# Placing the weighted sums and the row-maximum transposes of a fused attention loop elsewhere in TensorE's order

### What does this kernel compute?

```python
h = unfold(x, 7, 7, 3, 3, 3, 3) @ W.T + b            # (16, 720, 128)
h = h + attention_with_rotary(layernorm(h))          # 8 heads of 16 channels
t = layernorm(h)
q, k, v = t @ Wq + bq, t @ Wk + bk, t @ Wv + bv      # 8 heads again
scores = einsum('bqhd,bkhd->bhqk', q, k) / sqrt(16)
o = einsum('bhqk,bkhd->bqhd', softmax(scores), v) @ Wo + bo
r = layernorm(t + o) * ln1_g + ln1_b
probs = softmax(r @ gate_W + gate_b)                 # one expert for each token
out = (gelu(r @ W1[e] + b1[e]) @ W2[e] + b2[e]) * max(probs)
return h + out
```

### What does the change do?

Two things are changed. TensorE's weighted sums of the step before are issued after the step's second score (and the maximum tile that follows it), ahead of the first place of the chain pieces, and not after its fourth score. The transposes of a finished head's row maxima, on TensorE, and their copies on ScalarE are issued two steps after the step of the head's last maximum tile, and not one step after it. The order of the ring's uses follows `heads_in`.

```diff
@@ -117,6 +117,7 @@
 AHEAD = (0, 0, 1, 0, 1, 1, 1, 0)
+ROW_LAG = 2
 MAX_STEPS = ((0, 10), (1, 9))
@@ -156,11 +157,11 @@
 def heads_in(u, s):
 
-    if s == 0 and u == 0:
+    if u == 0 and s < ROW_LAG:
         return 0, range(0)
-    if s == 0:
-        return u, heads_of(*next_max(u - 1, STEPS - 1))
-    return u + 1, heads_of(*next_max(u, s - 1))
+    if s < ROW_LAG:
+        return u, heads_of(*next_max(u - 1, STEPS + s - ROW_LAG))
+    return u + 1, heads_of(*next_max(u, s - ROW_LAG))
@@ -855,9 +856,9 @@
                         for n in more[j:j + 1]:
                             maxima(u + 1, n)
                         if j == 1:
+                            if (u, s) != (0, 0):
+                                weighted(*((u, s - 1) if s else (u - 1, STEPS - 1)))
                             chain_steps(u, s, 0)
-                    if (u, s) != (0, 0):
-                        weighted(*((u, s - 1) if s else (u - 1, STEPS - 1)))
                     for n in more[GH:]:
                         maxima(u + 1, n)
                     for j in heads if s else ():
```

### What did one profiled run look like?

How to read it: one execution, slowest core, us unless ns; L and a number is a source line. 1 busy time by engine, 2 the same in 40 slices (tenths; PEclk the granted TensorE clock), 3 DMA queues, 4 the chain that set the end, 5 groups by cost and what they waited for, 6 DMA issues and landing times.

```text
span 533.1 us, 9525 instructions; the slowest of 8 cores (525.2 to 533.1 us)
## 1 busy us (share of the span) xinstructions
PE 465.2 (87%) x3026; PEld 314.0 (59%) x3026; DVE 320.8 (60%) x694; ACT 282.9 (53%) x684; POOL 140.6 (26%) x265
## 2 busy tenths in 40 slices
PE   3999999999999799999899998999998588862993
PEld 1899999998655344454344454444444136752983
DVE  2685509187689388577595774986774014562462
ACT  4401100101466767778766878777668465741451
POOL 3031100201524312234112334122213202443353
PEclk9999999999999999999999999999999787996898
DMA  7861601133000133300334002339200510016010
GB/s 188 266 200 61 204 1 46 30 73 67 1 1 2 28 73 72 117 0 10 72 70 138 1 1 42 75 63 214 100 1 11 129 40 5 22 42 163 16 34 24
DMA packets 22883, 36.01 MB, mean 68 GB/s; under 512 B 6092, under 2 KB 17260, under 8 KB 22738
## 3 DMA queue, kind: packets, MB, share of 16 engines
q1 hardware_dynamic: 21426, 32.31, 24.3%
q0 software_dynamic: 1408, 3.09, 2.0%
HBM read 23.45 MB, written 6.30 MB: 56 GB/s over the span
## 4 chain that ended last, share of the span: by engine, by line
PE 62%; DVE 10%; issue 9%; ACT 7%; POOL 4%; DMA 3%; ACTq 2%; DVEq 1%; POOLq 0%; another core or an unknown queue 0%; SPq 0%
PE ring L595 25%; PE O L595 20%; PE CV L595 16%; DVE rm L1130 5%; ACT P L931 3%; ACTq L1007 2%; DMA raw<-x 1%; POOL out L1460 1%; POOL sorted_rows L1452 1%; ACT stack_second L923 1%; POOL rmp L1372 1%; PE CV L763 1%; DMA sorted_rows<-tok_rows,slots 1%; DMA tile_rows<-sorted_rows 1%; POOL rm L1376 1%
## 5 line engine op out<-in xcount | busy, mean ns | idle before, releaser
L1130 DVE TENSOR_REDUCE rm<-ring 120x1 f32<-120x360 f32 x384 | 184.5, 526 | 70.1 <-PE ring L595 65.6
L931 ACT ACTIVATE P<-ring 120x360 f32<-120x360 f32 x384 | 153.1, 475 | 56.0 <-PE ring L595 47.7
L595 PE MATMUL ring<-stack_second 96*120 96x360 bf16 (+1 forms) x384 | 99.1, 336 | 9.8 <-ACT P L931 6.7
L595 PE MATMUL ring<-big 96*120 96x360 bf16 (+1 forms) x384 | 98.8, 327 | 3.3 <-ACT P L931 2.2
L595 PEld LDWEIGHTS ring<-stack_second 96*120 96x120 bf16 (+1 forms) x384 | 47.9, 134 | 60.7 <-issue 29.3
L595 PEld LDWEIGHTS ring<-big 96*120 96x120 bf16 (+1 forms) x384 | 48.6, 132 | 41.2 <-issue 20.9
L595 PE MATMUL O<-x_parts,wch 128*128 128x360 f32 x196 | 60.4, 371 | 0.0
L1372 POOL CAST rmp<-rm 120x6 bf16<-120x6 f32 x96 | 20.2, 210 | 145.8 <-DVE rm L1139 114.8
L595 PE MATMUL CV<-x_parts,wch 128*128 128x360 f32 x196 | 52.9, 346 | 0.0
L595 PE MATMUL O<-P,v_second 120*32 120x360 f32 x384 | 40.7, 497 | 2.0 <-ACT P L931 2.0
L963 ACT ACTIVATE P<-ring,b 128x120 f32<-128x120 f32 x104 | 29.0, 362 | 25.1 <-PE ring L595 20.4
(11 more groups left out here) (146 smaller groups left out, 555.9 us busy)
## 6 DMA issues: line engine op xcount, KB each, us to landing
raw<-x SPq DMA_DIRECT2D x8, 594.0 KB, 4.9
big<-parts SPq DMA_DIRECT2D x96, 45.0 KB, 2.1
stack_second<-parts SPq DMA_DIRECT2D x96, 45.0 KB, 2.1
w<-c_w SPq DMA_DIRECT2D x16, 256.0 KB, 5.1
sorted_rows<-c_empty SPq DMA_DIRECT2D x2, 1572.2 KB, 17.5
tile_rows<-sorted_rows SPq DMA_DIRECT2D x4, 483.8 KB, 7.1
raw<-x SPq DMA_DIRECT2D x3, 540.0 KB, 3.7
big<-w_conv SPq DMA_DIRECT2D x2, 640.0 KB, 9.2
```

What stands on the lines that cost most here:

```text
L595: return nc.tensor.matmul(out_ap, lhsT, rhs, start=start, stop=stop, skip_group_check=True, **kw)
L931: nc.scalar.activation(P[n % NP][:, j % 2, :], half(use)[0:KB, :], ACT.Exp, scale=SCALE).then_inc(read[slot(use)], 1)
L1130: nc.vector.tensor_reduce(rm[u % 2][:, n // 2, n % 2:n % 2 + 1], half(use)[0:KB, :], AX.X, ALU.max).then_inc(read[slot(use)], 1)
```

### How fast was the old version?

| | before |
|---|---|
| median of the executions | 534.32 us |
| the profiled execution's own time | 534.88 us |
| its span on the slowest core | 533.1 us (525.2 to 533.1 over the cores) |
| TensorE (PE) busy | 465.2 us (87%) |
| VectorE (DVE) busy | 320.8 us (60%) |
| ScalarE (ACT) busy | 282.9 us (53%) |
| GpSimd (POOL) busy | 140.6 us (26%) |
| granted TensorE clock, mean of that core | 0.967 |

### What did the forecast say?

TensorE, busy nine tenths of the attention loop, was taken to set the time. A gain of 7 to 8 us, less the sums' possibly doubled 1.3 us wait and 2 us of evacuation, left about 5 us: 529 us, range 518 to 538.

### Did it help?

The edit cost 1.2% of the run time.

| | before | after |
|---|---|---|
| median of the executions | 534.28 us | 539.44 us |
| the profiled execution's own time | 534.88 us | 539.60 us |
| its span on the slowest core | 533.1 us | 537.8 us |
| last weighted sum of the loop ends (mean of 8 cores) | 438.0 us | 444.0 us |
| of it the last unit, the one without maxima to make ahead | 35.8 us | 39.9 us |

The ratio after/before is 1.0118, with a 95% interval of 1.0061 to 1.0174: slower, by 5.2 us between the medians and by 1.2% by the ratio. Every ratio in this text compares only executions in which no die was in the slower state that this chip shows at times, while the medians are of all executions, so a ratio is not the quotient of two medians. The last two rows are read from the traces, as the end of the last matmul into O of each unit. So the loop itself is 6.0 us longer, 4.0 us of it in the last unit.

What follows compares the result with a forecast made beforehand.

Steps and rivals of the forecast that it cites:

- The transposes' wait: Attention loop, 195 to 415 us: TensorE's 3.8 us wait for GpSimd to split row maxima, nearly all to go.
- The ring's waits: TensorE's waits for exponentials and reductions, 2.8 and 1.3 us: half of the 4.1 us to go, filled by mid-step sums.
- The sums' own wait: Weighted sums lose half a step of slack; their 1.3 us wait for the previous step's exponentials may double.
- The accumulator's evacuation: First sums of each half unit wait for ScalarE's 497 ns evacuation: 0.1 to 0.2 us at 15 places, 2 us.
- The other side as it was named: ScalarE late in most steps: exposed exponentials 12 us, with evacuations 14, less 4: 544 us; slower by over 2%, chance 0.10.
- The 0.39 us between exponentials: Attention loop: the previous step's exponentials taken to run 0.39 us apart, also the price of one exposed exponential.

### Why was the prediction wrong?

What was forecast: a gain of 5 us to 529 us, 518 to 538 us. What came: 539.44 us against 534.28 us, slower by 1.2% by the ratio (1.0118).

**The main cause.** The weighted sums of a step need its last exponential. Behind the second score of the next step they come to TensorE's queue before that exponential is ready wherever a step has no maximum tiles to fill the time: 28 of the 96 steps, 12 of them the last unit. The gaps in TensorE's work ahead of the sums, summed over the loop, grew from 2.2 to 17.3 us, 15.2 us of them in those 28 steps. The third and fourth score stand behind the sums, so ScalarE then starves, and the two engines go round in a closed loop: a bare step, with neither maxima nor chain pieces, went from 1.45 us, which is ScalarE's own rate, to 2.18 us. With the sums put back behind the fourth score in those steps alone (and in one more with a single maximum tile) the kernel took 1.0005 of the time before, 0.9975 to 1.0034, and the last unit 35.6 us instead of 39.9 us (35.8 us before). In the trace after the change the scores do not overtake the waiting sums: at 408.76 us on core 0, where the sums had waited 1.06 us, the scores behind them start 0.75 us after the sums, and none runs during the wait. The Trainium skill, in the table at the head of "TensorE: Matmul & The Clock Gate", gives TensorE's queue a partial reorder window that pulls weight loads ahead of running matmuls; the trace agrees, since no score is pulled ahead. For an activation with immediate scale and bias the Trainium skill gives, in "ScalarE: Activation LUTs", section "What ACT_TABLE_LOAD costs", 186 ns and 0.833 ns a column, less 93 ns back to back: an estimate of 0.39 us for 360 columns, where the trace has the exponentials 0.36 us apart.

**The parts of the total.** With the row maxima's second step of lag alone the kernel took 0.9953 of the time before: a gain of 0.47%. With the sums moved behind the second score as well, but the chain pieces kept ahead of them, it took 1.0039: what then stands behind the sums, two scores and in most steps two maximum tiles, costs 0.86%. (With the sums behind the third score it took 0.9966, so nearly all of that goes with one score and the maximum tile that follows it.) With the whole change, which puts the chain pieces behind the sums too, it took 1.0118, another 0.79%. With them behind the sums only in the steps with maxima it took 1.0094, so they cost there; how much of the 0.79% lies in the other steps is not clear of the uncertainty. ScalarE evacuates a chain piece between its second and third exponential, and with the pieces behind the sums its waits for two kinds of them came to 6.6 us, against 2.1 us with the pieces ahead. With the sums alone moved and the row maxima left at one step of lag the kernel took 1.0158.

**The transposes' wait: right.** The forecast took off nearly all of the 3.8 us that TensorE waits for GpSimd to split the row maxima, and between 195 and 415 us, where it was read, the wait is gone; the second step of lag alone gave 2.5 us (0.47%). That other waits take a part of such a gain was in the forecast too.

**The ring's waits: wrong.** Of the 4.1 us that TensorE waits for a bank between 195 and 415 us, half was to go, because sums in mid-step would fill that time. In the same stretch the ring's waits rose to 7.2 us. Over the whole loop the gaps ahead of scores and maximum tiles stayed as they were, 12.0 us before and 11.8 us after: those ahead of the scores fell from 7.2 to 1.2 us, those ahead of the maximum tiles rose from 4.8 to 10.6 us. Seen round the cycle, scores and maxima between one set of sums and the next are as many as before; only the chain pieces moved, from between them to beside the sums, and they come late to ScalarE. With the chain pieces ahead of the sums the maximum tiles' gaps went from 10.6 back to 5.4 us. The idea was not empty: with the sums in mid-step behind the third score, and the chain pieces ahead of them, the third to the seventh unit took 179.9 us in the trace, against 180.5 us with the second step of lag alone and 183.3 us before the change.

**The sums' own wait: the step that failed.** It was forecast to double from the 1.3 us read between 195 and 415 us; there it came to 6.0 us, and over the whole loop the gaps ahead of the sums to the 17.3 us above. In that stretch about three of four steps carry maxima, while the last unit, without any, runs from some 402 us on to 438 us. (On the slowest core the convolution ends at 140 us and the first weighted sum runs at 145 us, not at about 190 us, so the loop's first 50 us were left out as well.) In the last unit the sums' wait on one core rose from 1.8 to 10.0 us. Of these, 5.5 us are two waits that fall where ScalarE reads the experts' numbers; before the change TensorE waited 3.2 us for banks there. So the net rise is 5.0 us. And the wait was counted by itself, without what stands behind it: ScalarE is busy for about three quarters of the loop and was taken to have slack, but it lives on the scores that the waiting sums hold back.

**The accumulator's evacuation: right in size.** The first sums of each half of a unit were to wait for the accumulator, 2 us in all, and between 195 and 415 us these waits came to 1.6 us.

**The other side as it was named** put an exponential exposed in a third of the steps at 12 us and the end at 544 us, because ScalarE would run late where it also carries chain pieces. It had the wait and the number of steps nearly right (28 of 95, with some 15 us more of gaps), but for another reason: these are the steps in which TensorE has no maximum tiles, and what they lose is the closed loop, 0.73 us in a bare step, which the forecast did not have. Other waits gave back 10 us of the 15 us, since a TensorE that waits for the sums waits less for banks and row maxima. The 0.39 us between exponentials in the forecast are 1.54 us over four of them; their starts are 0.36 us apart, since the last runs its full 0.47 us.

### What carries over to other kernels?

Where an in-order engine consumes what another engine makes of its own output, count what must stand between the two in its queue, in the step with the least filler and not in the mean step; if the consumer comes before the next producers, the engines take turns, and the step takes what both do in turn, here 2.18 us instead of 1.45 us. Move a consumer forward only past work that nobody waits for; past one score instead of two it cost nothing here that the intervals can tell (0.9966 against 0.9953). And price a change in every stage that runs the code, above all in the last, where the filler has run out: here 12 steps at the end made two thirds of the 6.0 us that the loop lost.

### What did the runs show that was not expected?

A wait that had grown by two thirds gave back little more when it was taken away. The moved sums raised TensorE's gaps ahead of the row-maximum transposes from 5.5 to 9.2 us. The second step of lag then took 8.8 us of them off, but all gaps together fell by only 3.4 us; without the moved sums it took 5.5 us off and all gaps fell by 2.8 us. The rest turned up ahead of the sums (14.5 to 17.3 us) and of the maximum tiles (7.1 to 10.6 us). By the times, the lag gave 0.40% with the moved sums (1.0158 against 1.0118, whose intervals overlap) and 0.47% without them, which cannot be told apart.

The clock took part. In the profiled execution before the change every core ran at full clock from the start of the loop to 410 us, and then at half clock, 1.2 of 2.4 GHz, for 10.2 us of the last unit, which took 35.3 to 36.2 us. After the change six cores again had 10.2 us of it there and took 38.7 to 39.7 us; core 1 had 13.7 us and took 41.8 us, core 5 had 17.1 us and took 42.2 us. So of the 4.0 us that the last unit lost on the mean of the cores, some 3.3 us come without a longer stretch at half clock. Three cores also fell to half clock for 3.4 us earlier in the loop, core 3 at 185 us and cores 1 and 4 at 381 and 384 us. The latter two fell some 2 us after TensorE had stood 1.27 us for a maximum reduction (core 0 shows the same wait and kept its clock, so that wait alone does not decide it); their seventh unit took 40.6 and 40.3 us, that of the six other cores 39.2 us. The stretches of core 1 from 375 to 400 us (PE, weight loads, DVE, ACT and POOL busy us with counts, granted clock, DMA share, GB/s), before:

```profile
375.00:400.00 25.00, 22.14 (x166) 11.64 (x164) 17.99 (x46) 18.39 (x46) 5.00 (x17) 1.00 0.01 2
```

and after:

```profile
375.00:400.00 25.00, 22.23 (x152) 11.30 (x149) 17.66 (x42) 16.80 (x41) 4.66 (x16) 0.93 0.00 1
```

TensorE is as busy in both, but did 152 matmuls instead of 166; core 0 of the same execution, which kept its clock, did 164 in 22.07 us. So the same busy share can hide a lower clock. Core 1 was the slowest of the execution after the change, with 1.4 us of its seventh unit and some 2.7 us of its last unit beyond the cores that kept to 10.2 us, so a part of the time measured by the slowest core is the clock's.
